# Scores times values as 64x64 squares of TensorE, with its loop turned and the third head's scores between output tiles

**Profile.** One profiled execution on the slowest core, in us unless ns is written; L12 is line 12 of the kernel. 1 busy time (PEld: TensorE's weight loads), 2 busy tenths in 40 slices (PEclk: granted clock), 3 DMA queues, 4 the chain that ended last, 5 costly groups with the idle time before them and its releaser, 6 DMA issues. The chain is left out here.

```text
span 2175.0 us, 37218 instructions
## 1 busy us (share of the span) xinstructions
PE 2113.2 (97%) x13392; PEld 1742.6 (80%) x13392; DVE 1454.7 (67%) x2053; ACT 1134.4 (52%) x1927; POOL 758.1 (35%) x883
## 2 busy tenths in 40 slices
PE   6999999999999999999999999999999999699998
PEld 5788888888888888788888888888888888466665
DVE  6666666666766667767666666666666766588885
ACT  4545455554545454455554545455554544366664
POOL 6343334342525243544334334334242523111110
PEclk9999999999999999999999999999999999799999
DMA  3111111111111120101111111111111111301110
GB/s 126 53 50 41 59 40 56 43 49 49 49 49 50 39 60 31 61 20 60 41 56 44 42 57 40 59 40 49 49 49 49 50 41 43 126 30 45 49 45 20
DMA packets 40495, 109.37 MB, mean 50 GB/s; under 512 B 4960, under 2 KB 9568, under 8 KB 40288
## 3 DMA queue, kind: packets, MB, share of 16 engines
q1 hardware_dynamic: 40128, 107.25, 15.6%
q10 hardware_dynamic: 288, 1.05, 0.1%
HBM read 104.09 MB, written 4.19 MB: 50 GB/s over the span
## 5 line engine op out<-in xcount | busy, mean ns | idle before, releaser
L320 POOL TENSOR_TENSOR raw<-raw 128x256 f32<-128x256 f32 x128 | 100.0, 781 | 584.3 <-DMA raw<-w_pairs 584.2
L829 PE MATMUL bank<-x_hi,w_hi_c 128*128 128x512 f32 x672 | 265.4, 395 | 1.9 <-DVE v L627 1.5
L834 PE MATMUL bank<-x_hi,w_lo_c 128*128 128x512 f32 x672 | 262.0, 390 | 0.0
L832 PE MATMUL bank<-x_lo,w_hi_c 128*128 128x512 f32 x672 | 261.7, 389 | 0.0
L881 PE MATMUL bank<-wo_hi,y_hi 128*128 128x512 f32 x512 | 206.7, 404 | 9.2 <-DVE y_lo L667 3.3
L882 PE MATMUL bank<-wo_lo,y_hi 128*128 128x512 f32 x512 | 202.5, 396 | 0.0
L883 PE MATMUL bank<-wo_hi,y_lo 128*128 128x512 f32 x512 | 202.3, 395 | 0.0
L351 POOL TENSOR_TENSOR sq_acc<-sq_acc,sq 128x512 f32<-128x512 f32 x124 | 160.0, 1291 | 81.9 <-ACT sq L513 68.7
L627 DVE TENSOR_TENSOR qk<-bank,qk 128x512 f32<-128x512 f32 x192 | 127.3, 689 | 85.2 <-ACT qk L482 42.6
L459 ACT ACTIVATE qk<-bank 128x512 f32<-128x512 f32 x192 | 115.0, 600 | 130.2 <-PE bank L834 129.9
L681 DVE TENSOR_TENSOR attn_acc<-attn_acc,bank 128x512 f32<-128x512 f32 x240 | 163.4, 682 | 24.7 <-PE bank L883 23.7
(11 more groups left out here) (157 smaller groups left out, 5581.0 us busy)
## 6 DMA issues: line engine op xcount, KB each, us to landing
raw<-w_pairs SPq DMA_DIRECT2D x126, 512.0 KB, 3.5
raw<-w_out SPq DMA_DIRECT2D x32, 512.0 KB, 3.5
raw<-ctx_in SPq DMA_DIRECT2D x16, 256.0 KB, 2.9
raw<-ctx_in SPq DMA_DIRECT2D x32, 128.0 KB, 3.1
xr<-x SPq DMA_DIRECT2D x4, 1024.0 KB, 10.8
out<-attn_acc SPq DMA_DIRECT2D x16, 256.0 KB, 2.0
attn_acc<-x SPq DMA_DIRECT2D x8, 256.0 KB, 6.0
decays<-decay SPq DMA_DIRECT2D x32, 64.0 KB, 3.1
```

The lines of the kernel that those rows point to most:

```text
L829: nc.tensor.matmul(bank[:, to], w_hi[w][:, a, s], x_hi[:, b, c], start=part in ("first", "only") and c == 0, stop=False, skip_group_check= ...
L832: nc.tensor.matmul(bank[:, to], w_hi[w][:, a, s], x_lo[:, b, c], start=False, stop=False, skip_group_check=True)
L834: i = nc.tensor.matmul(bank[:, to], w_lo[w][:, a, s], x_hi[:, b, c], start=False, stop=part in ("last", "only") and c == 1, skip_group_che ...
```

**Timings so far.**

- median of 3 executions: 2176.03 us (2172.88 to 2177.07)
- the profiled execution: its time, its span: 2177.07 us, 2175.0 us
- TensorE busy: 2113.2 us (97%), 13392 passes
- TensorE weight loads (overlap the passes): 1742.6 us (80%), 13392
- VectorE busy: 1454.7 us (67%)
- ScalarE busy: 1134.4 us (52%)
- GpSimd busy: 758.1 us (35%)
- granted TensorE clock, mean: 0.993

**Task.**

```python
q, k, v = silu(hidden_states @ qkv_w.T)          # 32 heads of 128
def step(kv, blk):
    cq, ck, cv = blk
    scores = jnp.einsum('bhnd,bhmd->bhnm', cq, ck) * diag_decay
    intra = jnp.einsum('bhnm,bhmd->bhnd', scores, cv)
    inter = jnp.einsum('bhnd,bhde->bhne', cq * q_decay, kv)
    kv_next = kv * block_decay + jnp.einsum('bhnd,bhne->bhde', ck * k_decay, cv)
    return (kv_next, intra + inter)
xf = attn * rsqrt(mean(attn * attn) + EPS)
out = (sigmoid(hidden_states @ gate_w.T) * norm_w * xf) @ out_w.T
```

**Change tried.** The score tile loses its zeros: it is now 128x64, with the two sequences of a token tile one under the other. `weigh` multiplies each sequence by itself: keys of 64 rows, values in two column halves of 64, and 64 tokens, four squares of the array for one tile and head (the first tile of the first head keeps 128 columns). The results lie in one bank for the first sequences of the tiles and one for the second, where before a bank held one head. The squares, gates and splits of ScalarE and VectorE follow through strided views; the clearing of the scores is gone, and VectorE multiplies the scores by the decays in one instruction instead of two. `sq` has twice the room. TensorE's body is cut in two functions and its loop runs from behind the output tiles that follow VB. Scores of the third head stand between output tiles 1 and 2, and VectorE adds output tiles 0 and 1 ahead of two cuts of weights.

```diff
--- before.py
+++ after.py
@@ -108,11 +108,11 @@
         normw = sb(own, "normw", [P, HEADS])
         qk = sb(own, "qk", [P, 2, 2, BT])
         v = sb(own, "v", [P, 2, TT, 2 * HG * HD])
-        scores = sb(own, "scores", [P, HG, HT, P])
+        scores = sb(own, "scores", [P, HG, HT, SEQ])
         gate = sb(own, "gate", [P, HG, 2, BT])
         y_hi = sb(own, "y_hi", [P, HG, BT], F32R)
         y_lo = sb(own, "y_lo", [P, HG, BT], F32R)
-        sq = sb(own, "sq", [P, HG, BT])
+        sq = sb(own, "sq", [P, 2, HG, BT])
         stats = sb(own, "stats", [P, HT, 6])
         mv = sb(own, "mv", [P, HT, 2])
         rstd = sb(own, "rstd", [P, HT])
@@ -134,7 +134,7 @@
         x_tile_landed = [sem(f"x_tile_landed{i}") for i in range(HT)]
         x_rest_landed = sem("x_rest_landed")
         const_landed, normw_landed, decay_landed = (sem(n) for n in ("const_landed", "normw_landed", "decay_landed"))
-        consts_set, scores_cleared = sem("consts_set"), sem("scores_cleared")
+        consts_set = sem("consts_set")
         raw0_landed, raw1_landed = sem("raw0_landed"), sem("raw1_landed")
         mixed0, mixed1 = sem("mixed0"), sem("mixed1")
         hi_a, hi_b, hi_c, hi_o = (sem(n) for n in ("hi_a", "hi_b", "hi_c", "hi_o"))
@@ -213,6 +213,15 @@
 
             return ap.rearrange("p (t n) -> p t n", t=2) if call in (VA, VB) else ap
 
+        def y_part(b, top):
+
+            return bank[:, y_bank[b][top]].rearrange("p (h i n) -> p h i n", h=HG, i=TT)
+
+        def by_tokens(tensor, top):
+
+            first = top * SEQ
+            return tensor.rearrange("p h (i n) -> p h i n", i=TT)[:, :, :, first:first + SEQ]
+
         def before(half, d):
 
             return None if half == 0 and at(d, 0) else (half, d - 1) if not at(d, 0) else (half - 1, LAST)
@@ -256,7 +265,7 @@
                     load(raw0, w_pairs[d, G23], raw0_landed)
                     sp.wait_ge(w_o, count(half, d, 2, 1))
                     load(raw1, w_pairs[d, QK3], raw1_landed)
-                    sp.wait_ge(scores_ready, count(half, d, 8, 4))
+                    sp.wait_ge(scores_ready, count(half, d, 4, 2))
                     load_decays(2 * d + 1)
                     sp.wait_ge(w_a, count(half, d, 6, 6))
                     if not following:
@@ -269,7 +278,7 @@
                     load(raw1, w_out[d, 1], raw1_landed)
                     sp.wait_ge(w_b, count(half, d, 4, 6))
                     load(raw0, w_pairs[following[1], QK0], raw0_landed)
-                    sp.wait_ge(scores_ready, count(half, d, 8, 8))
+                    sp.wait_ge(scores_ready, count(half, d, 4, 4))
                     load_decays(2 * following[1])
                     sp.wait_ge(w_o, count(half, d, 2, 2))
                     load(raw1, w_pairs[following[1], QK1], raw1_landed)
@@ -337,18 +346,18 @@
                 def last_block(half, d, call):
                     pool.wait_ge(c_sig, count(half, d, 32, 4 * call + 2))
                     o = result(call, 1, 1)
-                    nc.gpsimd.tensor_tensor(o, o, shaped(call, sq[:, 0]), ALU.mult).then_inc(c22_ready, 1)
+                    nc.gpsimd.tensor_tensor(o, o, shaped(call, sq[:, 0, 0]), ALU.mult).then_inc(c22_ready, 1)
 
                 def squares(half, d, s):
                     for b in range(2):
+                        pool.wait_ge(sq_made, count(half, d, 8, 4 * s + 2 * b + 2))
                         for h in range(HG):
-                            pool.wait_ge(sq_made, count(half, d, 8, 4 * s + b * HG + h + 1))
                             acc = sq_acc[:, (half * 2 + b) * BT:(half * 2 + b + 1) * BT]
                             if at(d, 0) and s == 0 and h == 0:
-                                nc.gpsimd.tensor_copy(acc, sq[:, h]).then_inc(sq_added, 1)
+                                nc.gpsimd.tensor_copy(acc, sq[:, b, h]).then_inc(sq_added, 1)
                             else:
                                 pool.wait_ge(sq_added, count(half, d, 8, 4 * s + b * HG + h))
-                                nc.gpsimd.tensor_tensor(acc, acc, sq[:, h], ALU.add).then_inc(sq_added, 1)
+                                nc.gpsimd.tensor_tensor(acc, acc, sq[:, b, h], ALU.add).then_inc(sq_added, 1)
 
                 def body(half, d):
                     following = after(half, d)
@@ -359,8 +368,6 @@
                     else:
                         mix1(half, d, 1, 2)
                         last_block(half, d, VA)
-                    if half == 0 and at(d, 0):
-                        nc.gpsimd.memset(scores[:, :, :, :], 0.0).then_inc(scores_cleared, 1)
                     last_block(half, d, VB)
                     mix0(half, d, 2)
                     last_block(half, d, QK0)
@@ -472,12 +479,12 @@
                         second_gap()
                     act.wait_ge(c_added, count(half, d, 24, 3 * call + 2))
                     if call in (QK2, QK3):
-                        act.wait_ge(sq_added, count(half, d, 8, 3))
+                        act.wait_ge(sq_added, count(half, d, 8, 1))
                     elif before(half, d):
-                        act.wait_ge(sq_added, count(half, d, 8, -1))
+                        act.wait_ge(sq_added, count(half, d, 8, -3))
                     if SILU[call] or before(half, d):
                         act.wait_ge(c22_ready, count(half, d, 6, SILU[call]))
-                    nc.scalar.activation(shaped(call, sq[:, 0]), result(call, 1, 1), ACT.Sigmoid).then_inc(c_sig, 1)
+                    nc.scalar.activation(shaped(call, sq[:, 0, 0]), result(call, 1, 1), ACT.Sigmoid).then_inc(c_sig, 1)
                     act.wait_ge(c_added, count(half, d, 24, 3 * call + 3))
                     nc.scalar.activation(result(call, 0, 1), shaped(call, bank[:, THIRD]),
                                          ACT.Sigmoid).then_inc(c_sig, 1)
@@ -502,22 +509,20 @@
                     nc.scalar.activation(gate[:, 1, 0], bank[:, CHAIN], ACT.Sigmoid).then_inc(c_sig, 1)
 
                 def square(half, d, s, b):
-                    for h in range(HG):
-                        act.wait_ge(pv_mm, count(half, d, 8, 4 * s + b * HG + h + 1))
-                        if b == 0:
-                            act.wait_ge(c22_ready, count(half, d, 6, (4, 6)[s]))
-                            if s or before(half, d):
-                                act.wait_ge(sq_added, count(half, d, 8, 4 * s + h - 1))
-                        else:
-                            act.wait_ge(sq_added, count(half, d, 8, 4 * s + h + 1))
-                        nc.scalar.activation(sq[:, h], bank[:, y_bank[b][h]], ACT.Square).then_inc(sq_made, 1)
+                    if b == 0:
+                        act.wait_ge(c22_ready, count(half, d, 6, (4, 6)[s]))
+                    if s or before(half, d):
+                        act.wait_ge(sq_added, count(half, d, 8, 4 * s + 2 * b - 2))
+                    for top in range(2):
+                        act.wait_ge(pv_mm, count(half, d, 8, 4 * s + 2 * b + top + 1))
+                        nc.scalar.activation(by_tokens(sq[:, b], top), y_part(b, top), ACT.Square).then_inc(sq_made, 1)
 
                 def y_high(half, d, s, b):
-                    for h in range(HG):
-                        act.wait_ge(y_made, count(half, d, 8, 4 * s + b * HG + h + 1))
-                        if b == 1:
-                            act.wait_ge(out_mm, count(half, d, 16, 8 * s + TT))
-                        nc.scalar.activation(y_hi[:, h], bank[:, y_bank[b][h]], ACT.Copy).then_inc(y_hi_ready, 1)
+                    if b == 1:
+                        act.wait_ge(out_mm, count(half, d, 16, 8 * s + TT))
+                    for top in range(2):
+                        act.wait_ge(y_made, count(half, d, 8, 4 * s + 2 * b + top + 1))
+                        nc.scalar.activation(by_tokens(y_hi, top), y_part(b, top), ACT.Copy).then_inc(y_hi_ready, 1)
 
                 def turned_hi(half, pieces):
                     for p, r in pieces:
@@ -648,23 +653,21 @@
                     if h == 0:
                         dve.wait_ge(decay_landed, count(half, d, 32, 16 * s + 16))
                     dve.wait_ge(s_mm, count(half, d, 4, 2 * s + h + 1))
+                    nc.vector.tensor_tensor(scores[:, h], bank[:, 7].rearrange("p (t n) -> p t n", t=HT),
+                                            decays[:, h, None, :].broadcast_to([P, HT, SEQ]),
+                                            ALU.mult).then_inc(scores_ready, 1)
+
+                def gated(half, d, s, b):
+                    dve.wait_ge(c_sig, count(half, d, 32, 4 * (G01, G23)[s] + 4))
                     for top in range(2):
-                        r = slice(top * SEQ, (top + 1) * SEQ)
-                        nc.vector.tensor_tensor(scores[r, h, :, r], bank[r, 7].rearrange("p (t n) -> p t n", t=HT),
-                                                decays[r, h, None, :].broadcast_to([SEQ, HT, SEQ]),
-                                                ALU.mult).then_inc(scores_ready, 1)
-
```

(67 more changed lines are left out.)

**Forecast.** The prediction took TensorE, busy 97% of the span, to bound the kernel. Its terms: 2176 - 40 (stages) - 6 (scores and adds between output tiles) + 2 (turned loop) = 2132 us, range 2112 to 2166.

**Effect.** The kernel now needs 1.5% less time.

| | before | after |
|---|---|---|
| median | 2176.49 us (2172.88 to 2177.07) | 2143.41 us (2141.13 to 2144.5) |
| span of the profiled execution | 2175.0 us | 2139.3 us |
| TensorE busy, passes | 2113.2 us, 13392 | 2082.8 us, 16208 |
| VectorE busy | 1454.7 us | 1399.9 us |
| mean granted TensorE clock | 0.993 | 0.993 |

The kernel takes 0.9849 of the time before (95% interval 0.9835 to 0.9864), 33 us less. The forecast was 2132 us with a range of 2112 to 2166.

A forecast was written before the change was run, and what follows sets the result against it.

The forecast's parts named there:

- TensorE's stream bounds the kernel: Whole kernel: TensorE is busy 97% of the span, so shortening its own stream shortens the kernel nearly one for one.
- Four squares run side by side: Scores times values: the array takes four 64x64 passes together, as context projections start four within 0.02 us.
- The size of a stage: Scores times values: 30 rounds at 75 ns, 2.25 us instead of 3.49, removing 1.24 us a stage, 40 us in 32.
- Scores between output tiles: Output tiles: moved scores and VectorE's earlier adds close gaps at the third and next tile, 0.4 us a quad, 6 us.
- The turned loop "gives nothing" and costs 0 to 4 us: TensorE's loop: same work, only guards against a branch laid bare by dense short passes; 0 to 4 us lost.
- The strongest way to the other side: Scores times values: 34 ns issue price per pass, 120 passes take 4.1 us, kernel about 2189 us; slower given 0.10.

**Why the prediction had the side right and the size too large.**

The forecast was 2132 us with a range of 2112 to 2166; the kernel took 2143.4 us, against 2176.5 before. A stage here is the product of scores and values for two heads, and a round the passes in it that start together. The main cause of the gain is that scores times values runs on four 64x64 squares of TensorE at once: its 32 stages fell from 111.9 to 86.5 us. The second is the order: with the third head's scores and VectorE's adds put back alone the kernel took 2156.6 us, 13 us more. The turned loop guards both: with TensorE's branch alone put back behind the squares the kernel took 2174.4 us and nothing was left of the gain, and with the code of that kernel also shifted it took 2153.6 us.

- **TensorE's stream bounds the kernel.** Right as far as the change went: 25.4 us from the stages and 12.1 us from the output tiles, less 3.6 us in the projections around them, came out of the time. It holds little further. With 128 columns kept in one half of each stage instead of both, the stages fell by 13.1 us more and the kernel by only 2 us, within its uncertainty (2141.1 us): TensorE then waited 5.4 us for ScalarE's copy, which stands behind four squarings and two splits, and 11.5 of the 13.1 us came back. ScalarE's work starts with the first half of a stage, and that run shortened only the second.
- **Four squares run side by side.** Right. Four 64x64 passes start within 0.02 us, and a round comes every 58 ns.
- **The size of a stage: this is the term that was mis-sized.** The forecast took 75 ns for each of 30 rounds, 2.25 us. Measured: 2.69 us, 14 us over the 32 stages. The count was short: 120 passes make 28 rounds of four squares and 4 rounds of two passes that keep 128 columns, 32 rounds, 2.40 us at the same price. And the forecast had one price for all. The squares beat it: 28 rounds of 58 ns are 1.6 us. (The 68 ns that it started from, a stage's time over its rounds, held that stage's way in and out; inside, its rounds came every 58 ns too.) The 4 wide rounds and the changes of shape around them take the other 1.1 us, for which the sum had nothing: the first squares start 0.37 us after the first wide pass, and each half of a stage takes 1.34 us where 16 rounds of squares would be 0.93 us. With the wide rounds in one half only, the stage took 2.28 us, 0.41 us less. The width explains little of that: with 128 columns throughout, a round came every 112 ns, so two wide rounds instead of two of squares are 0.11 us. The other 0.30 us, an estimate, is what changing the shape and changing it back costs. With 128 columns throughout the stage took 3.72 us and the kernel 2171.5 us.
- **Way into and out of the squares.** Left out of the sum. A stage now starts 0.32 us after the pass ahead of it instead of 0.23, about 2.7 us in 32 stages, and one wait of 1.1 us for ScalarE's copy is new. The projections of queries, keys and gates took 3.6 us more in total.
- **Scores between output tiles.** Right in kind, 6 us forecast, 12.1 us less measured in the projection out. The gaps at the third and fourth tile were read from one quad and counted as 0.4 us; the eight tiles of a quad took 0.6 us less in nearly every quad (23.4 to 22.8), and 3.0 us less in the last quad of the first half (27.6 to 24.6), which the forecast did not look at.
- **The turned loop "gives nothing" and costs 0 to 4 us.** Right that it is only a guard: the kernel before with its loop turned took 2175.7 us, no change. But it cost nothing, and what it guards against is far larger than the forecast let a reader think.
- **The strongest way to the other side** was a price of 34 ns for each pass issued, 2189 us. It is ruled out: 120 passes took 2.69 us, 22 ns each, 124 passes with fewer wide rounds took 2.28 us, and 64 passes that were all wide took 3.72 us.

Put together from the forecast: 2132 + 14 for the size of the stages + 3.6 for the projections around them - 6 for the order - 2 for the loop is about 2142 us, against 2143.4 measured.

**What to carry to other kernels.**

Packing small matmuls into four squares pays, at 58 ns for a round of 64 columns in float32, if the shape stays the same through the stage: changing to another shape and back cost about 0.3 us by the estimate above, as much as five rounds of squares. Count the rounds by their shapes, and give the changes between shapes a term of their own. Before making a stage denser, look at what ends first behind it, here ScalarE's copy and the branch of the loop; put the branch behind long passes. When a loop's code grows, read the duration of its branch and the instruction fetches in each loop, since the same body was fetched nine times a turn in one place (104 fetches in all) and not at all in another (59).

**What the runs showed of the hardware that was not expected.**

- A loop branch of 0.23 us showed as 0.5 us of idle TensorE behind 120 passes of about 22 ns, and not at all behind 32 passes of 109 ns. In the kernel before, 16 passes of the stage had still to start when the branch began, the last of them 1.78 us later. With the branch behind the squares it was 8 passes, the last of them 0.11 us later, and the next pass came 0.53 us after the branch's end.
- Code fetched anew made the branch 2.1 to 3.4 us. In the run with the branch behind the squares the granted clock was 0.58 over the four us behind one gap, and behind the five gaps it was 0.50 for 27 us together; the values right behind them took 13.2 us more.
- Going from 64x128 to 64x64 tiles: the first squares start 208 ns after the last wide round, where squares follow squares in 58 ns and wide rounds follow each other in 112 ns. The first pass behind a stage comes 149 ns after the last squares; behind the full 128x128 passes of before it was 31 ns.
- Rounds of two 64x128 tiles that stream 64 columns came every 112 ns inside a stage, no faster than full 128x128 passes that stream 128. Rounds of two 128x64 tiles and of four 64x64 tiles, both streaming 64, came every 58 ns. In these four cases the time of a round went with the columns of its weights.
